# Hard-selection attention: choice of the first batch ahead of the second, key stack built on chip, query stacks filled from SBUF

**Profiler page.** How to read it: one execution, slowest core, us unless ns; L and a number is a source line. 1 busy time by engine, 2 the same in 40 slices (tenths; PEclk the granted TensorE clock), 3 DMA queues, 4 the chain that set the end, 5 groups by cost and what they waited for, 6 DMA issues and landing times. The chain is left out here.

```text
span 1078.3 us, 12804 instructions
## 1 busy us (share of the span) xinstructions
PE 921.6 (85%) x4044; PEld 466.9 (43%) x4044; DVE 654.7 (61%) x1333; ACT 461.7 (43%) x920; POOL 329.4 (31%) x334
## 2 busy tenths in 40 slices
PE   5879878999999965998899999979588887559975
PEld 2435534333323233567555555544222223434554
DVE  4856558888899443453365556545588884546443
ACT  3786444777777720221333333313037675003320
POOL 7226636100000011563264555532200000325514
PEclk9989999999999985998999999988859999659998
DMA  4040053033228107233900000003211100363000
GB/s 143 1 147 0 1 103 54 1 46 49 54 61 288 44 30 280 88 118 133 381 33 1 1 1 1 1 18 86 45 30 37 37 22 1 127 250 98 11 10 30
DMA packets 42715, 77.19 MB, mean 72 GB/s; under 512 B 9058, under 2 KB 28050, under 8 KB 41498
## 3 DMA queue, kind: packets, MB, share of 16 engines
q1 hardware_dynamic: 37290, 62.84, 19.9%
q0 software_dynamic: 4400, 13.11, 3.8%
q10 hardware_dynamic: 960, 0.43, 0.1%
HBM read 53.75 MB, written 13.10 MB: 62 GB/s over the span
## 5 line engine op out<-in xcount | busy, mean ns | idle before, releaser
L1066 DVE TENSOR_REDUCE c_amx<-PS 128x1 f32<-128x512 f32 x256 | 158.8, 683 | 29.7 <-PE PS L966 29.5
L1156 ACT ACTIVATE c_aE<-PS 128x512 f32<-128x512 f32 x256 | 132.5, 602 | 47.1 <-PE PS L978 46.9
L1839 POOL TENSOR_SCALAR s_Pn<-s_Pr,s_rs 128x512 f32<-128x512 f32 x64 | 100.1, 1566 | 105.6 <-DVE s_rs L1865 105.5
L68 POOL TENSOR_SCALAR rstd<-mv 128x4 f32<-128x4 f32 x8 | 1.9, 235 | 343.1 <-DVE mv L91 343.0
L966 PE MATMUL PS<-c_aKs,c_aQs 99*128 99x512 bf16 x256 | 95.0, 383 | 7.4 <-DMA c_aQs<-area 4.0
L978 PE MATMUL PS<-c_aQs,c_aKs 99*128 99x512 bf16 x256 | 94.5, 380 | 3.5 <-ACT c_aE L1156 2.3
L1066 DVE TENSOR_REDUCE h_amx<-PS 128x1 f32<-128x512 f32 x128 | 79.6, 683 | 24.0 <-PE PS L966 23.8
L1923 ACT ACTIVATE s_Pr<-PS,s_nmx 128x512 f32<-128x512 f32 x64 | 44.0, 688 | 116.2 <-DVE s_nmx L1858 116.2
L1856 DVE TENSOR_REDUCE s_mx<-PS 128x1 f32<-128x512 f32 x64 | 44.2, 691 | 69.0 <-PE PS L1970 69.0
L1156 ACT ACTIVATE h_aE<-PS 128x512 f32<-128x512 f32 x128 | 66.5, 602 | 30.7 <-PE PS L978 30.5
L966 PE MATMUL PS<-h_aKs,h_aQs 99*128 99x512 bf16 x128 | 54.2, 429 | 22.4 <-DMA h_aQs<-h_q_stack 21.6
(11 more groups left out here) (421 smaller groups left out, 1738.9 us busy)
## 6 DMA issues: line engine op xcount, KB each, us to landing
area<-in_e_w SPq DMA_DIRECT2D x16, 512.0 KB, 9.6
area<-in_g_w SPq DMA_DIRECT2D x8, 1024.0 KB, 15.9
c_aKs<-area SPq DMA_DIRECT2D x48, 128.0 KB
g_B<-in_g_b SPq DMA_DIRECT2D x1, 4096.0 KB, 15.8
c_aQs<-area SPq DMA_DIRECT2D x48, 64.0 KB
early<-in_ctxT SPq DMA_DIRECT2D x2, 1024.0 KB, 7.8
e_B<-in_e_b SPq DMA_DIRECT2D x1, 2048.0 KB
ctx_T<-in_h_ctxT SPq DMA_DIRECT2D x1, 2048.0 KB, 14.5
```

Source lines behind the costliest of these rows:

```text
L1066: dve.tensor_reduce(self.mx[:, qt, j, half:half + 1], PS[:, n % MB, :], AX.X, ALU.max).then_inc(self.max_done, 1)
L1156: act.activation(self.E[kt % 2][:, j, :], PS[:, MB + x % XB, :], ACT.Exp, scale=0.25).then_inc(self.exp_done, 1)
L1839: pool.tensor_scalar(Pn[g % NPB][:, :], Pr[g % NPB][:, :], rs[:, g % NPB:g % NPB + 1], None, ALU.mult).then_inc(pn_ready, 1)
```

**Old kernel.**

| what | value |
|---|---|
| time, median of 3 runs | 1079.73 us (1079.20 to 1089.59) |
| the profiled execution's own time | 1080.09 us |
| its span in the profile | 1078.3 us |
| its mean granted TensorE clock | 0.928 |
| TensorE busy | 921.6 us (85%) |
| VectorE busy | 654.7 us (61%) |
| ScalarE busy | 461.7 us (43%) |
| GpSimd busy | 329.4 us (31%) |
| first chunk scores against the context | 740.47 us |
| first attention scores of the stage | 781.33 us |
| start of its first exponential | 799.83 us |
| start of its last transposed scores | 909.4 us |

**Computes.**

```python
qp = jnp.einsum('bld,ed->ble', q, Wq)
scores = jnp.einsum('bld,bmd->blm', qp, kv)
idx = jnp.argmax(scores, axis=-1)
mem = jnp.take_along_axis(kv, idx[..., None], axis=1)
mkv = jnp.einsum('bld,ed->ble', mem, Wkv)
mk, mv = jnp.split(mkv, 2, axis=-1)
qh = qp.reshape(b, l, h, dh).transpose(0, 2, 1, 3)
logits = jnp.einsum('bhld,bmd->bhlm', qh, mk) * scale
attn = jax.nn.softmax(logits, axis=-1)
out = jnp.einsum('bhlm,bmd->bhld', attn, mv)
out = out.transpose(0, 2, 1, 3).reshape(b, l, d)
return jnp.einsum('bld,ed->ble', out, Wc)
```

**Patch.** The first batch's two query chunks, four choices and keys come ahead of the second batch's, and three of the second batch's choices are interleaved with the first unit's maxima; the keys of the second batch are taken inside the first unit. VectorE splits the gathered keys and values in token order, writes the six slots of the stack into one tile per batch, TensorE transposes it (99 rows at once) and ScalarE copies it; the key stack is then made once per batch. The stacks in HBM, their stores and loads are gone: each unit's query stack is filled by seven DMAs, six from the split queries in SBUF and one from HBM for the three tail rows, into one of four buffers (`NQ = 4`). `QUERY_SLOTS`, used by another stage already, is `((0, 1, 2), (3, 4), (5,))`. ScalarE copies the queries straight from PSUM, and GpSimd makes the remainders of three of four chunks. The classes and functions `Splitter`, `store_query_tails`, `store_parts` and `load_unit` are removed. Constant changes and plain renamings of buffer indices are left out below.

```diff
@@ -917,8 +911,9 @@
 
         self.PS, self.ident, self.identb, self.loads = PS, ident, identb, loads
         self.NK, self.KT, self.C, self.KH = NK, NK // P, TB * NK // BANK, KH
-        self.Qs = [sb(f"Qs{n}", [ROWS, GH, S], BF16) for n in range(3)]
-        self.Ks = [sb(f"Ks{n}", [ROWS, KH, NK], BF16) for n in range(3)]
+        self.Qs = [sb(f"Qs{n}", [ROWS, GH, S], BF16) for n in range(NQ)]
+        self.Ks = [sb(f"Ks{n}", [ROWS, KH, NK], BF16) for n in range(NKB)]
+        self.NQ, self.key_buffer, self.value_unit, self.wait_keys = NQ, lambda u: u % NKB, lambda u: u, None
         self.E = [sb(f"E{n}", [P, GH, S]) for n in range(2)]
         self.mx = sb("mx", [P, TB, GH, 2])
         self.m = sb("m", [P, TB, GH])
...
-                pe.wait_ge(self.loaded[u % 3], (u // 3 + 1) * (16 * self.loads))
+                pe.wait_ge(self.loaded[u % self.NQ], (u // self.NQ + 1) * (16 * self.loads))
+                if self.wait_keys:
+                    self.wait_keys(pe, u)
             if n >= MB:
...
-    at = Attention(nc, ctx, stage, PS, "h_a", S, 1, sh.ident, sh.identb, 6)
-    at.V = VB
+    wq, wc = sb("wq", [P, KD, D]), sb("wc", [P, KD, D])
+    V = sb("V", [P, B, TB, 1, VW])
+    NQ = 4
+    loads = 1 + sum(map(len, QUERY_SLOTS))
+    at = Attention(nc, ctx, stage, PS, "h_a", S, 1, sh.ident, sh.identb, loads, NQ, B)
+    at.V, at.value_unit, at.key_buffer = V, lambda u: u // NG, lambda u: u // NG
     ctxT = sh.context.ctxT
-    wq = sb("wq", [P, KD, D])
     QF = sb("QF", [P, KD, T])
     QP = [sb(f"QP{n}", [P, KD, T], BF16) for n in range(3)]
-    KP = [sb(f"KP{n}", [HD, B, S], BF16) for n in range(3)]
+    R = [at.E[1][:, n, :] for n in range(KD * B)]
     top = sb("top", [P, NT, 8])
     idx = sb("idx", [P, NT, 8], U32)
     row = sb("row", [P, NT], U32)
     GM = sb("GM", [P, NT, 2 * HD])
-    q_stack = nc.dram_tensor("h_q_stack", [UNITS, Q_DRAM, GH, S], BF16, kind="Internal").ap()
-    k_stack = nc.dram_tensor("h_k_stack", [UNITS, K_DRAM, 1, S], BF16, kind="Internal").ap()
+    KR = sb("KR", [P, NT, HD])
+    KS = sb("KS", [P, NT, ROWS + 1], BF16)
 
     w_in, wc_in = sem("w_in"), sem("wc_in")
...
-        return KP[part][:, n - NQC, :]
-
-    LATER = 2
-    spl = Splitter(nc, ctx, at.E[1][:, :, :], "h_s", dst, [P] * NQC + [HD] * B, NQC + B)
     projection = OutputProjection(at, sh, sem, wc, wc_in, 1)
+
+    def chunk(n):
+        b, m = divmod(n, KD)
+        return slice(None), m, slice(b * S, (b + 1) * S)
+
+    def query_bank(n):
+        return PS[:, (4, 5, 0, 1)[n], :]
+
+    def score_banks(i):
+        return PS[:, 4 + 2 * (i % 2):6 + 2 * (i % 2), :]
+
+    def key_bank(b):
+        return PS[0:ROWS, (3, 7)[b], :].bitcast(BF16)[:, 0:S]
 
     with stage, nc.Block() as block:
 
@@ -2117,42 +2047,45 @@
         def _(sp):
...
-            at.sync(sp, load_unit(sp, at, q_stack, k_stack), rest)
+
+            def tails(u):
+                sp.dma_start(at.Qs[u % NQ][TAIL:ROWS, :, :].rearrange("r h n -> r (h n)").bitcast(U16),
+                             A["q_tail"]).then_inc(at.loaded[u % NQ], 16)
+
+            def query_part(u, p):
+                b, g = divmod(u, NG)
+                src = QP[p][g % 2 * 64:g % 2 * 64 + 64, g // 2, b * S:(b + 1) * S]
+                for slot in QUERY_SLOTS[p]:
+                    sp.dma_start(at.Qs[u % NQ][slot * HD:(slot + 1) * HD, :, :], src).then_inc(at.loaded[u % NQ], 16)
+
+            for u in range(NQ):
+                tails(u)
+            for u in range(UNITS):
+                n = u // 2
+                if u >= NQ:
+                    sp.wait_ge(at.av_done, (u - NQ + 1) * at.KT)
+                    tails(u)
+                for p in range(3):
+                    if n == 0:
+                        sp.wait_ge((p0_ready, p1_ready, p2_ready)[p], 1)
+                    else:
+                        sp.wait_ge(far_p2_ready, n)
+                    query_part(u, p)
 
         @block.gpsimd
         def _(pool):
-            pool.memset(VB[:, :, :, :, :], 1.0).then_inc(v_ones, 1)
...
+            pool.memset(V[:, :, :, :, HD:VW], 1.0).then_inc(ends_set, 1)
+            pool.memset(KS[:, :, TAIL:TAIL + 2], 1.0).then_inc(ends_set, 1)
+            pool.memset(KS[:, :, TAIL + 2:ROWS + 1], 0.0).then_inc(ends_set, 1)
             pool.wait_ge(sh.context.stored, 16)
+
+            def rest(n):
+                pool.wait_ge(p0_ready, n + 1)
+                pool.tensor_tensor(R[n], QF[chunk(n)], QP[0][chunk(n)], ALU.subtract).then_inc(far_r_ready, 1)
+
+            def last_part(n):
...
@@ -2161,77 +2094,122 @@
                                             in_offset=bass.IndirectOffsetOnAxis(ap=row[:, i:i + 1], axis=0),
                                             ).then_inc(found[b], 16)
 
+            rest(1)
+            last_part(1)
             find(0)
-            spl.gpsimd(pool, NQC, NQC + 1)
+            for n in (2, 3):
+                rest(n)
+            for n in (2, 3):
+                last_part(n)
             find(1)
-            spl.gpsimd(pool, NQC + 1, NQC + 2)
             projection.following.gpsimd(pool)
 
         @block.vector
         def _(dve):
             nm.vector(dve)
-            for n in range(NQC):
-                dve.wait_ge(qf_mm, n + 1)
-                dve.tensor_copy(spl.buffer(dve, n), PS[:, 4 + n, :]).then_inc(spl.f_ready, 1)
-                if n > 0:
-                    spl.rest(dve, n - 1)
-            spl.rest(dve, NQC - 1)
+            dve.wait_ge(p0_ready, 1)
+            dve.tensor_tensor(R[0], QF[chunk(0)], QP[0][chunk(0)], ALU.subtract).then_inc(r_ready, 1)
+            dve.wait_ge(p1_ready, 1)
+            dve.tensor_tensor(QP[2][chunk(0)], R[0], QP[1][chunk(0)], ALU.subtract).then_inc(p2_ready, 1)
+            at.set_ones(dve)
+            own = Chain(dve, ks_own)
 
             def best(i):
 
-                b = i // TB
-                bank = 2 * (i % 2)
                 dve.wait_ge(sc_mm, i + 1)
-                dve.max(top[:, i, :], PS[:, bank:bank + 2, :]).then_inc(top_ready, 1)
+                dve.max(top[:, i, :], score_banks(i)).then_inc(top_ready, 1)
                 dve.wait_ge(top_ready, i + 1)
                 dve.max_index(idx[:, i, :], top[:, i, :],
-                              PS[:, bank:bank + 2, :].rearrange("p h n -> p (h n)")).then_inc(idx_ready, 1)
...
 
             def take_found(b):
 
-                dve.wait_ge(kT_mm, b + 1)
-                dve.tensor_copy(spl.buffer(dve, NQC + b), PS[0:HD, 7, :]).then_inc(spl.f_ready, 1)
-                for g in range(NG):
-                    last = dve.tensor_copy(VB[:, b * NG + g, :, 0, 0:HD], GM[:, b * TB:(b + 1) * TB, HD:2 * HD])
-                last.then_inc(v_ready, 1)
-                spl.rest(dve, NQC + b)
-
-            for i in range(TB + LATER):
+                i = slice(b * TB, (b + 1) * TB)
+                k = KS[:, i, :]
+                dve.wait_ge(found[b], 16 * TB)
+                dve.wait_ge(ends_set, 3)
+                own.link(dve.tensor_copy(k[:, :, 0:HD], GM[:, i, 0:HD]))
+                own.link(dve.tensor_tensor(KR[:, i, :], GM[:, i, 0:HD], k[:, :, 0:HD], ALU.subtract))
+                own.link(dve.tensor_copy(k[:, :, HD:2 * HD], KR[:, i, :]))
+                dve.tensor_tensor(k[:, :, 2 * HD:3 * HD], KR[:, i, :], k[:, :, HD:2 * HD], ALU.subtract).then_inc(ks_ready, 1)
+                dve.tensor_copy(k[:, :, 3 * HD:5 * HD], k[:, :, 0:2 * HD]).then_inc(ks_ready, 1)
+                dve.tensor_copy(k[:, :, 5 * HD:6 * HD], k[:, :, 0:HD]).then_inc(ks_ready, 1)
+                dve.tensor_copy(V[:, b, :, 0, 0:HD], GM[:, i, HD:2 * HD]).then_inc(v_ready, 1)
+
+            for i in range(TB):
                 best(i)
-            dve.wait_ge(v_ones, 1)
             take_found(0)
-            for i in range(TB + LATER, NT):
-                best(i)
-            at.set_ones(dve)
-            at.vector(dve, between=lambda: take_found(1), meanwhile=lambda: projection.vector(dve, 0))
+            best(TB)
+
+            def prologue(dve, c):
+                if c < TB - 1:
+                    best(TB + 1 + c)
+
+            def during(dve, u, kt):
+                if (u, kt) == (0, 1):
+                    take_found(1)
+
+            at.vector(dve, meanwhile=lambda: projection.vector(dve, 0), prologue=prologue, during=during)
             projection.vector(dve, 1)
 
         @block.scalar
         def _(act):
             nm.scalar(act)
-            for n in range(NQC):
-                b, m = divmod(n, KD)
-                act.wait_ge(spl.f_ready, n + 1)
-                act.activation(QF[:, m, b * S:(b + 1) * S], spl.F[n % 2], ACT.Copy).then_inc(qf_ready, 1)
-                spl.scalar(act, n, n + 1)
-            spl.scalar(act, NQC, NQC + 1)
-            spl.scalar(act, NQC + 1, NQC + 2)
-            act.wait_ge(spl.p2_ready, NQC + B)
-            at.scalar(act)
+
+            def take_queries(n):
+                act.wait_ge(q_mm, n + 1)
```

(134 more changed lines are left out.)

21 lines of the change are left out of this document (2 added, 19 removed).

**After the run.** New time over old: 0.9847, so faster.

The changed kernel takes 1064.87 us (median of 4 runs, 1063.86 to 1066.94), beside 1081.58 us for the kernel before on the same chip: ratio 0.9847, 95% interval 0.9808 to 0.9886, so 1.5% faster.

A forecast was written before the change was run, and what follows sets the result against it. The prediction took one chain, with both stacks' HBM round trip, to bound the start of the hard-selection stage. Gains of 13 + 2.5 + 2 = 17.5 us, less 0.5 for issue and conflicts, gave 1063 us, range 1055 to 1072.

The forecast's parts named there:

- First scores 20 us earlier: Start of the hard-selection stage: without the stacks' HBM round trip, first attention scores start near 761 us, 20 us earlier.
- the forecast of 738: Start of the hard-selection stage: context scores start near 738 us (740.47 before), with two query chunks instead of four ahead.
- 6 were counted: Between the last choice and the first scores: gather, splitting, transposes and copy take about 6 us.
- First exponential 13 us earlier: Start of the hard-selection stage: first exponential comes near 787 us instead of 799.83, 13 us gained.
- the price of the choices moved behind the first scores: Behind the first scores: three second-batch choices, 2.7 us each with small steps, cost 8 us of VectorE beside 20 maxima.
- 2 to 3 us of half clock spared: After the gap ahead of first scores: running TensorE through it spares some half clock, 2 to 3 us.
- 2 us in the steady part, by the fourth buffer: Steady part, where PE waits 10.1 us in six places for query stacks: loads start a unit earlier, 2 us gained.
- VectorE was counted as nearly full: Steady part: VectorE is nearly full, so the fourth buffer's gain was counted as only 2 us.
- The way to a slower time: Six units: 1 KB row fills from SBUF land late, 5 us each, giving 1093 us; slower by over 1%: chance 0.03.

**Why the prediction was right.**

The prediction was 1063 us, 16.7 us below the kernel before, and the measured difference is also 16.7 us (1081.58 to 1064.87 us). The mechanism forecast is the one that the traces show, but the match to a tenth is luck: the interval of the ratio spans 12 to 21 us, and of the three terms of the sum (13 us to the first exponential, 2.5 of clock, 2 in the steady part) the second did not come and the third was less than half of what was measured.

The main cause is the one forecast: the first attention scores no longer wait for query and key stacks that are stored to HBM and loaded again. TensorE stood idle for 11.57 us ahead of them; it now waits 0.78 us, for ScalarE's copy of the keys. With all of the change but its new order, the stage took 145.1 us instead of 167.6 us, 22.5 us less. The traces divide this. The first scores come 14.6 us earlier: 10.4 by the wait, and some 4 us because the context scores end sooner. Another 3.9 us come up to the third unit, 3.0 of them while the second batch's keys no longer stand ahead of the first exponential, and 5.2 in the five units that follow; 1.1 are lost in the first maxima. These parts are read from one execution of each kernel, and not each was tested alone. In the kernel before, with both stacks left in HBM, query loads issued early and a fourth buffer brought 10.3 of the 22.5 us. The new order, which the change brings with it, gives 6.8 us back (151.9 us). The whole gain in the stage is what is left, 15.7 us.

- "First scores 20 us earlier": 24.1 us. The mechanism was right: the context scores began 3 us before the forecast of 738, and from the end of the fourth choice to the first scores it took 6.3 us, where 6 were counted. The profile named the query stack for the wait of 11.57 us, and that was in part the queue: the queries' load was issued behind the store of the keys. With that load issued ahead of the store (and a fourth buffer), and HBM kept for both stacks, the wait fell to 4.5 us and was for the keys. The bare trip of one batch's keys, a store and a load of one DMA each, put back into the changed kernel, took 3.9 us from store to scores, 1.8 and 2.1 us for the two, and made the stage 3.3 us longer. The Trainium skill, page "DMA: Bandwidth & Descriptors", section "Anatomy of one DMA — SWDGE (gpsimd) path", puts the fixed cost of a DMA issued by GpSimd at about 2.0 us, mostly the wait until the write is confirmed. The two measured here, issued from SyncE and with the moving of some 100 KB each in their time, came near that figure.
- "First exponential 13 us earlier": 11.3 us, near by two errors that met. The step that failed is the price of the choices moved behind the first scores, set at 8 us of VectorE beside its maxima: from the first scores to the first copy of maxima it took 27.6 us and 10.3 before, 17.3 more. The price counted one engine's work. In a round TensorE's context scores (3.6 us) overlap VectorE's choice and four maxima (5.2 us) only in part, since with three banks TensorE waits 2.8 us before it may start the next choice's scores, and VectorE then waits 2.1 to 3.8 us for them: a round takes 7.3 to 9.0 us. With the three choices made ahead of the first scores, the stage was 5.9 us shorter. What made up for it was not counted either: the scores were 4 us earlier than forecast, and behind the maxima 4.5 us were won, as the first exponential no longer waits for the second batch's keys to be split (8.2 us before, 3.7 after).
- "2 to 3 us of half clock spared": no saving shows, and the step fails in its mechanism, that running TensorE through the gap would spare the low clock. The granted clock was 0.50, which is 1.2 of 2.4 GHz, in the 23 us from the first scores on before. After, it was 0.94 in the 28 us of interleaving, of which TensorE was busy 60%, and 0.53 in the 11 us that follow, as the windows below show. The low stretch is shorter, but it still covers the first exponentials, where scores and exponentials come every 0.85 us as they did before; and one group of context scores in the interleaving took 5.3 us instead of 3.6 us, its first 3.3 us at a granted clock of 0.55. Nor is a gap ahead of the scores what brings the low clock: with the stacks on chip and the context scores of all eight tiles ahead of the first attention scores, TensorE was busy 27.5 of 28 us, waited no more than 1.64 us at once, and was granted 0.63 in the next 13 us and 0.53 in the 8 after. What sets it off there stays open.
- "2 us in the steady part, by the fourth buffer": 5.2 us over five units, and not by the buffer alone. A unit takes 13.10 us with the stacks filled from SBUF, with three buffers as with four; and it takes 13.10 us with both stacks loaded from HBM, if there are four. Only three buffers and HBM together give 14.14 us: loads that may start late and take 7.7 us from first issue to scores. The term was too small because VectorE was counted as nearly full; it was held up by late scores in each unit.
- The way to a slower time, fills that land too late, did not occur. No unit waited for a fill with four buffers, and with three a unit took no longer.

The windows of the changed kernel (busy us and instructions of each engine; then granted clock, DMA share, GB/s):

```profile
757.00:785.00 28.00, 16.88 (x45) 6.63 (x42) 19.64 (x32) 1.63 (x3) 6.05 (x6) 0.94 0.01 2
785.00:796.00 11.00, 9.95 (x31) 3.00 (x31) 10.09 (x21) 5.95 (x10) 0.00 (x0) 0.53 0.01 1
```

that of the kernel before:

```profile
781.00:804.00 23.00, 18.17 (x41) 4.67 (x42) 18.93 (x37) 5.42 (x9) 1.14 (x1) 0.50 0.10 19
```

and those of the kernel with the stacks on chip and all context scores ahead of the first attention scores, which start at 767.31 us:

```profile
739.00:767.00 28.00, 27.53 (x68) 12.14 (x66) 20.72 (x38) 3.75 (x8) 12.18 (x12) 1.00 0.18 55
767.00:780.00 13.00, 10.02 (x20) 1.89 (x20) 12.83 (x25) 0.17 (x1) 1.22 (x2) 0.63 0.01 3
780.00:788.00 8.00, 7.68 (x25) 2.75 (x29) 7.38 (x13) 5.22 (x9) 0.00 (x0) 0.53 0.00 0
```

**What to carry to other kernels.**

A wait that the profile puts down to one transfer may be owed to what that transfer's issue stood behind: read the issue times in its queue before pricing the transfer. Moving work of two engines into a loop that both share can cost more than the larger of their shares, where neither can run ahead: here a round took 7.3 us, for 5.2 us of VectorE's work and 4.5 of TensorE's. Price such an interleaving by the round. Whether more banks would let them overlap was not tried. And starting a unit earlier is worth only what is left at its first result: here 24 us at the first scores were 7 us at the end of the first maxima. Last, look behind the place where the change acts for work that it moves away: 4.5 us here came from the second batch's keys, which the forecast had not priced.

**What was not expected of the hardware.**

- Bulk traffic delays a small gather. With eight stores and twelve loads of the query stacks under way, the rows of the indirect DMA kept VectorE waiting 5.27 us, and 2.54 us beside the fills from SBUF. No unit waited for the query stacks themselves. In the kernel before, six query loads issued early had the same effect on TensorE: it waited 1.64 us for the gathered rows, and without these loads not at all.
- A fill of a unit by seven DMAs, six of them from SBUF, was ready within 6.0 us of its first issue, of which 4.0 us were issuing; the six loads from HBM with three buffers, which bring the unit's keys as well, took 7.7 us, of which 2.2 us were issuing.
- From the last copy of maxima to the end of the program the work is the same in all these kernels, and took 180.0 to 185.4 us in the traces, at a mean granted clock of 0.87 in the two shortest and 0.85 in the two longest. A change of 1.5% in a program of this length is better read between two moments inside the stage than from the whole time alone.
